# Graph attention on one core: the comparison for the turned one-hots as an operation of two inputs, one of them a column in PSUM

**Profile.** How to read it: one execution, slowest core, us unless ns; L and a number is a source line. 1 busy time by engine, 2 the same in 40 slices (tenths; PEclk the granted TensorE clock), 3 DMA queues, 4 the chain that set the end, 5 groups by cost and what they waited for, 6 DMA issues and landing times.

```text
span 2216.4 us, 42512 instructions
## 1 busy us (share of the span) xinstructions
PE 1620.2 (73%) x11986; PEld 1555.6 (70%) x11986; DVE 2113.1 (95%) x4349; ACT 1725.6 (78%) x2717; POOL 1615.2 (73%) x1640
## 2 busy tenths in 40 slices
PE   5467777777776777777777777877876777777775
PEld 4467767767776777777777766867776776777765
DVE  3589999999999999999999999999999999999998
ACT  1488888888888887888888888887887887888873
POOL 0677777777777777777777777777777777777771
PEclk9888898898889888989988998898889989988987
DMA  6654445455454454454454454354454454454430
GB/s 187 225 193 133 133 163 180 132 170 174 132 178 167 132 182 160 132 178 166 132 183 161 132 189 156 132 194 150 132 197 147 133 204 140 133 208 135 135 132 20
DMA packets 114811, 347.24 MB, mean 157 GB/s; under 512 B 47245, under 2 KB 74116, under 8 KB 101228
## 3 DMA queue, kind: packets, MB, share of 16 engines
q1 hardware_dynamic: 60418, 239.37, 29.1%
q0 software_dynamic: 52224, 107.06, 17.5%
q10 hardware_dynamic: 2142, 0.49, 0.1%
HBM read 337.04 MB, written 9.74 MB: 156 GB/s over the span
## 4 chain that ended last, share of the span: by engine, by line
DVE 36%; POOL 21%; issue 19%; DMA 11%; PE 10%; ACT 1%; ACTq 1%; DVEq 1%; POOLq 0%; SPq 0%
POOL gath L711 21%; DMA gath<-xs_table,src_i 10%; DVE tbuf L1126 5%; DVE Z L1193 5%; DVE tbuf L1117 5%; DVE onehot L1098 4%; DVE Z L1109 4%; DVE onehotT L1090 4%; PE ps_sum L806 3%; PE ps_z L793 3%; PE ps_z L794 3%; DVE logit L1132 2%; PE ps_z L747 1%; DVE ps_ends L1156 1%; DMA xr_table<-Z 1%
## 5 line engine op out<-in xcount | busy, mean ns | idle before, releaser
L711 POOL DMA_INDIRECT gath<-xs_table,src_i x1632 | 1614.3, 989 | 558.2 <-issue 466.9
L793 PE MATMUL ps_z<-we_sb,edgeT 128*128 128x128 f32 x3264 | 728.5, 310 | 29.9 <-DMA xr_buf<-xr_table 19.8
L794 PE MATMUL ps_z<-xr_buf,onehotT 128*128 128x128 f32 x3264 | 718.1, 306 | 0.0
L806 PE MATMUL ps_sum<-Z,onehot 128*128 128x132 f32 x3264 | 477.2, 295 | 315.0 <-DVE att L1212 203.4
L806 PEld LDWEIGHTS ps_sum<-Z,onehot 128*128 128x128 f32 x3264 | 430.8, 205 | 347.3 <-DVE onehot L1098 131.9
L793 PEld LDWEIGHTS ps_z<-we_sb,edgeT 128*128 128x128 f32 x3264 | 585.5, 224 | 35.7 <-issue 20.0
L794 PEld LDWEIGHTS ps_z<-xr_buf,onehotT 128*128 128x128 f32 x3264 | 583.4, 223 | 0.0
L899 ACT ACTIVATE tbuf<-Z,c_zmax 128x512 f32<-128x512 f32 x408 | 293.9, 720 | 309.0 <-DVE Z L1109 308.4
L906 ACT ACTIVATE tbuf<-tbuf,c_zmax 128x512 f32<-128x512 f32 x408 | 294.7, 722 | 13.3
L909 ACT ACTIVATE tbuf<-tbuf,c_one 128x512 f32<-128x512 f32 x408 | 294.6, 722 | 13.3
L912 ACT ACTIVATE tbuf<-tbuf,c_one 128x512 f32<-128x512 f32 x408 | 294.6, 722 | 13.3
(11 more groups left out here) (103 smaller groups left out, 727.4 us busy)
## 6 DMA issues: line engine op xcount, KB each, us to landing
edge_buf<-in_edge_attr_dram SPq DMA_DIRECT2D x51, 2048.0 KB
dst_wide<-in_dst_dram SPq DMA_DIRECT2D x51, 2048.0 KB
gath<-xs_table,src_i POOLq DMA_INDIRECT x1632, 2.5
xr_buf<-xr_table SPq DMA_DIRECT2D x51, 64.0 KB
xr_in<-xr_table SPq DMA_DIRECT2D x51, 64.0 KB
x_in<-in_x_dram SPq DMA_DIRECT2D x51, 64.0 KB
out_dram<-y_out SPq DMA_DIRECT2D x51, 64.0 KB, 1.6
xs_table<-dst_wide SPq DMA_DIRECT2D x2, 896.0 KB
```

The source lines that it names most:

```text
L711: nc.gpsimd.indirect_dma_start(gath[:, t, :], None, xs_dram, bass.IndirectOffsetOnAxis(ap=src_i[:, b, t:t + 1], axis=0))\
L793: nc.tensor.matmul(ps_z[q][:, j, :], edgeT[:, q, j, :], we_sb[:, :], start=True, stop=False)
L794: mm = nc.tensor.matmul(ps_z[q][:, j, :], onehotT[:, g % NR, j, :], xr_buf[:, b, :], start=False, stop=True)
L806: mm = nc.tensor.matmul(ps_sum[:, 0:ZC], onehot[:, g % NO, t - a, :], Zv[:, b, t, :], start=(t == 0), stop=(t == T - 1))
```

**Timings so far.**

- time, median of 3: 2218.68 us (2217.08 to 2218.9)
- profiled execution, its own time: 2218.34 us
- its span: 2216.4 us
- VectorE (DVE) busy: 2113.1 us, 95%
- ScalarE (ACT) busy: 1725.6 us, 78%
- TensorE (PE) busy: 1620.2 us, 73%
- GpSimd (POOL) busy: 1615.2 us, 73%
- comparison for the turned one-hots (L1090): 408 times, 287.3 us
- granted TensorE clock, mean: 0.884

**Task.**

```python
sent   = einsum('ef,fhd->ehd', nodes[senders], Ws_k) + Ws_b
e_att  = sent + einsum('ef,fhd->ehd', edges, We_k) + We_b
recv   = einsum('ef,fhd->ehd', nodes[receivers], Wr_k) + Wr_b
logits = einsum('ehd,do->eho', mish(e_att + recv), attn_w) + attn_b
w      = exp(logits - segment_max(logits, receivers)[receivers])
w      = w / segment_sum(w, receivers)[receivers]
msg    = (w * e_att).reshape(E, 128)
x      = layernorm(x + segment_sum(msg, receivers))
```

**Patch.** The node numbers `node_f` (one column for each window, one row for each partition) lie in 51 columns of the PSUM tensor that holds VectorE's other small operands, not in SBUF. The comparison reads them as a second input of the size of the first, a column repeated 4 x 128 times, and not as a scalar of each partition.

```diff
-        node_f = sb("node_f", [P, W])
...
         weight = ps_dve[:, D + 2 * T:D + 2 * T + T * H].rearrange("p (t h) -> p t h", h=H)
+        node_f = ps_dve[:, 512 - W:512]
...
                 numbers = dst_wide[:, b, :].rearrange("p (e t) -> p t e", t=T)
-                nc.vector.tensor_scalar(onehotT[:, g % NR, 0:n, :], numbers[:, a:a + n, :], node_f[:, bass.ds(w, 1)],
-                                        None, ALU.is_equal).then_inc(onehotT_ready, 1)
+                node = node_f[:, bass.ds(w, 1)].unsqueeze(2).to_broadcast([P, n, P])
+                nc.vector.tensor_tensor(onehotT[:, g % NR, 0:n, :], numbers[:, a:a + n, :], node, ALU.is_equal)\
+                    .then_inc(onehotT_ready, 1)
```

**Estimate beforehand.** The prediction took VectorE, 95% busy, to bound the kernel. Saving 31 ns times 408 gave 12.6 us; returned waits and the starts' 25 ns cut it to about 10, taken as 9.5: 2209 us, range 2203 to 2221.

**Effect.** New time over old: 1.0555, so slower.

The changed kernel takes 2341.89 us (median of 8 runs, 2339.62 to 2342.59) against 2218.64 us for the kernel before in the same comparison: a ratio of 1.0555, 95% interval 1.0543 to 1.0566, so 5.5% slower. The forecast was 2209 us, and its range ended at 2221.

A forecast was written before the change was run, and what follows sets the result against it.

The forecast's parts named there:

- VectorE bounds the kernel: In the window loop of the kernel before: VectorE busy 95% of the span, so how long the comparison holds it counts.
- The new form takes 674 ns, as the other one-hot comparison does: At the changed comparison: two inputs take 674 ns, not 705; 31 ns times 408 is 12.6 us, about 10 by starts.
- The present form is slow at 705 ns because it reads integers 32 words apart; the new one would then take 710 to 730: Strongest counter-case, at the comparison: two inputs read scattered words too, plus PSUM; 710 to 730 ns, nothing won, 2222 us.
- GpSimd has room left at 73% busy: At the gathers on GpSimd: the engine is 73% busy, so disturbing them less would not move the kernel's end.
- would not move the end: Aside on GpSimd's gathers: one comparison operand outside SBUF disturbs them less, but this gains no kernel time.

**Why the prediction was wrong.**

**The main cause.** The comparison reads its receiver numbers one word at a time, each 32 words from the last, and in the two-input form every one of the 512 reads pays for that. With the numbers side by side and nothing else changed, the two-input comparison took 666 ns and the kernel 2199.37 us; as the change has it, 1026 ns and 2341.89 us. That is 360 ns for 512 numbers, 0.70 ns each.

The comparison of before, with one input and a scalar, pays for the scattered reading too, but less: 705 ns against 495 with its numbers side by side, 210 ns. So two things make up the 321 ns between 705 and 1026. The two-input form itself takes 171 ns more than the one-input form when both read in order (666 less 495), and the scattered reading costs it 150 ns more (360 less 210). In the kernel's time the same change of form costs 123 us with the numbers 32 words apart, and 13 us with the numbers side by side (2199.37 against 2186.42).

The Trainium skill, "Vector Engine (DVE) Microarchitecture Reference", section 5.2 "Measured stream behaviour on trn2", gives 1.73 ns for a column when one source hops by 4 KiB at every element, and 1.054 when all streams are in order. The same section says that runs of two neighbouring words on an 8-byte boundary are enough for the full rate. This case agrees, though its hops are of 32 words only. By the other one-hot comparison (674 ns for 512 elements) and this addition of 128 elements in the kernel before, a streamed operation has 135 ns that don't grow with its length and 1.05 ns for each element; 1026 less 135, over 512, is 1.74 ns.

```profile
L1224 DVE TENSOR_TENSOR y<-ps_ends,x_in 128x128 f32<-128x128 f32 x51 | 13.8, 270 | 0.2
```

And 256 pairs with jumps of 16 words between them took 671 ns in the median, against 669 in order.

**"VectorE bounds the kernel": right for the changed kernel, half the truth for the kernel before.** VectorE was busy for 95% of the span of the kernel before, and of the 132.9 us that it was given more to do, 123.6 showed in the span. So 0.32 us more in one instruction became 5.5%. In the changed kernel 78% of the chain that ended last is VectorE's. In the kernel before it is 36%, and the gathers hold nearly as much, 21% on GpSimd and 10% in their transfers:

```profile
DVE 36%; POOL 21%; issue 19%; DMA 11%; PE 10%; ACT 1%; ACTq 1%; DVEq 1%; POOLq 0%; SPq 0%
```

That kernel stood at two limits at once. More work on VectorE shows nearly whole in such a kernel; less work on it need not.

**"The new form takes 674 ns, as the other one-hot comparison does": the step that failed.** The forecast took its price from an operation with the same opcode, the same 128x512 shape and the same kind of PSUM column. Its other input, `iota_f`, is a row that lies in order, though. The new comparison's other input comes by `rearrange("p (e t) -> p t e", t=T)`, 32 words from number to number. The profile's shape, "128x512", shows no stride; the source line does. The forecast expected 31 ns less for each instruction by the means and 25 by the starts, and got 321 more.

**"The present form is slow at 705 ns because it reads integers 32 words apart; the new one would then take 710 to 730": the right mechanism at about a tenth of its price.** This stood in the forecast as the strongest case against it, with 2222 us. It took the 31 ns between 705 and 674 for the whole cost of the scattered reading. But 705 was no mark of an unhurt instruction. With the numbers side by side the one-input form took 474 ns in the median, less than the 538 that 512 elements need at 1.05 ns even with no fixed part: it does more than one element in a step. So the 705 ns of before were a fast form carrying some 210 ns of penalty (235 by the medians, 709 less 474), by chance close to what a two-input operation takes unhurt. The Trainium skill, "Vector Engine (DVE) Microarchitecture Reference", section 5.1 "Performance modes — why throughput varies by op and dtype", describes such a form: with one source, and source and destination in SBUF, both read ports stream one half of it each, and an operation of two tensors has no port left for that. The medians in order, 474 ns with one input and 669 with two, agree with it. If the one-input form does work as two readers of 256 numbers each, its penalty is 0.82 ns for each step by the means and 0.92 by the medians, more than the 0.70 of the two-input form; no run shows why it is more. By that reading the change gave up the half of the reads that went in parallel and kept a penalty for each; that two readers are at work is argued from the times, not shown.

**The column in PSUM and the mixed types: neither good nor bad for VectorE.** With the column in SBUF the comparison took 1026 ns, with the numbers read as float32 it took 1026 ns again, and the kernels took 2340.35 and 2340.47 us.

**"GpSimd has room left at 73% busy": wrong, without harm to this result.** Its gathers in the kernel before:

```profile
L711 POOL DMA_INDIRECT gath<-xs_table,src_i x1632: 940/944/1932, 51.2 to 2173.2; - x182
```

An undisturbed gather takes 0.94 us, and another 0.30 us pass before the next, most of which the page books as idle for "issue" (466.9 us in all). From the first gather at 51 us to the end of the last at 2174 us, GpSimd paused longer than 0.35 us only once, for 12 us. It had no room at all. In the changed kernel it paused 141 times, as VectorE was late, so that limit did not show in the result. It showed when the one-input comparison was made shorter by reading side by side: VectorE's busy time fell by 77.6 us and the span by 36.5 only, about as much as the gathers became shorter (1614.3 to 1580.0 us), and the waits for gathered rows rose from 5.5 to 39.9 us. The forecast's aside that milder gathers "would not move the end" rests on the same room. With the two-input comparison read side by side, VectorE's busy time fell by 14.1 us (2113.1 to 2099.0), the gathers' by 64.8 (1614.3 to 1549.5), and the span by 19.6, more than VectorE's work did.

**What to carry to other kernels.**

Before an operation of one input on VectorE is turned into one of two, or priced by a neighbour with the same shape, read the access pattern of each input in the source. Here an input whose words stood alone, 32 words apart, cost 0.70 ns more for each word in a two-input operation, and pairs of neighbours 16 words apart cost next to nothing (671 ns against 669 in order); the one-input form of SBUF to SBUF hid a like penalty behind its faster reading. Where a duration happens to match the plain rate, try the instruction with its input in order before taking it for the plain rate. And an engine's load is its busy time plus the "issue" time between its instructions; only what is left of the span beside both is room.

**What the runs showed of the hardware.**

The placement of an operand on VectorE changes how long gathers take on GpSimd. With the same 1026 ns comparison, the gathers average 1012 ns with both inputs in SBUF, 947 with the second in PSUM, and 950 with it there and the numbers read as float32. Before the change, with one input and the faster reading, it was 989, and there single gathers beside a comparison took 1.28 or 1.44 us where most take 0.94. In that trace 188 of the 556 gathers that overlap one of these comparisons took over 1.1 us, and 2 of the other 1,076; in the changed kernel it was none of the 597 that overlap one. GpSimd's timeline in the kernel before:

```profile
1150.73 0.94 POOL L711 DMA_INDIRECT gath<-xs_table,src_i  x1 [0.31 <-issue]
1151.98 1.28 POOL L711 DMA_INDIRECT gath<-xs_table,src_i  x1 [0.30 <-issue]
1153.56 0.94 POOL L711 DMA_INDIRECT gath<-xs_table,src_i  x1 [0.30 <-issue]
```

The comparison of that stretch ran from 1151.72 to 1152.43, over the start of the long gather. The Trainium skill, "GPSIMD Engine Reference", section 1 "Specifications", says that GpSimd shares its SBUF interfaces with VectorE and is disturbed by VectorE's two-port modes and by operations with two inputs in SBUF; these means agree. So the change did take 68 us off GpSimd's busy time (1614.3 to 1546.0 us on the gathers' line), in a kernel whose end did not hang on it.
